# Expert 0 ahead of the norm's factor, one semaphore per image, tiles of two layers in turns

**Profiler page.** One profiled execution on the slowest core, in us unless ns is written; L12 is line 12 of the kernel. 1 busy time (PEld: TensorE's weight loads), 2 busy tenths in 40 slices (PEclk: granted clock), 3 DMA queues, 4 the chain that ended last, 5 costly groups with the idle time before them and its releaser, 6 DMA issues. The chain is left out here.

```text
span 550.8 us, 17976 instructions
## 1 busy us (share of the span) xinstructions
PE 495.4 (90%) x7888; PEld 370.5 (67%) x7888; DVE 343.8 (62%) x545; ACT 353.5 (64%) x658; POOL 27.5 (5%) x49
## 2 busy tenths in 40 slices
PE   3789999899999999999999999998889989989880
PEld 1279999899997766666756666567566666665560
DVE  4840002310027577767677666667869998999896
ACT  1233332333337888877887878868768778788666
POOL 0000000000000000000000000000010301203340
PEclk9999999999999999999999999999999999999995
DMA  8999987367000000000000000000000102112025
GB/s 338 415 420 386 334 317 302 143 228 316 1 1 4 4 3 2 2 4 1 4 2 2 4 2 2 2 3 4 1 4 2 62 20 77 42 40 79 26 91 190
DMA packets 12267, 53.45 MB, mean 97 GB/s; under 512 B 1176, under 2 KB 1432, under 8 KB 8096
## 3 DMA queue, kind: packets, MB, share of 16 engines
q1 hardware_dynamic: 12048, 52.19, 24.6%
q10 hardware_dynamic: 144, 0.13, 0.1%
HBM read 43.93 MB, written 8.39 MB: 95 GB/s over the span
## 5 line engine op out<-in xcount | busy, mean ns | idle before, releaser
L940 PEld LDWEIGHTS psum<-s_src,g_sb 128*64 128x64 f32 x2560 | 79.8, 138 | 31.8 <-issue 22.9
L1215 DVE TENSOR_TENSOR st<-arena 128x576 f32<-128x576 f32 x128 | 90.8, 751 | 0.8
L940 PE MATMUL psum<-s_src,g_sb 128*64 128x64 f32 x2560 | 88.7, 224 | 0.0
L917 PE MATMUL psum<-c2w,out 64*64 64x320 f32 x1024 | 85.1, 442 | 0.7 <-DVE arena L1296 0.7
L509 ACT ACTIVATE g_sb<-psum 128x640 f32<-128x640 f32 x128 | 83.3, 708 | 0.7 <-PE psum L917 0.6
L423 ACT ACTIVATE s_src<-psum,cst 128x128 f32<-128x128 f32 x128 | 36.4, 370 | 68.6 <-PE psum L778 68.5
L501 ACT ACTIVATE s_src<-psum 128x1152 f32<-128x1152 f32 x64 | 72.0, 1125 | 11.8 <-PE psum L896 11.8
L891 PEld LDWEIGHTS psum<-cst,st 128*128 128x128 f32 x512 | 55.0, 141 | 29.5 <-issue 23.3
L891 PE MATMUL psum<-cst,st 128*128 128x128 f32 x512 | 70.3, 280 | 3.6 <-issue 2.2
L778 PE MATMUL psum<-st,arena 128*128 128x128 f32 x512 | 60.5, 276 | 0.2 <-issue 0.2
L778 PEld LDWEIGHTS psum<-st,arena 128*128 128x128 f32 x512 | 59.4, 192 | 1.4 <-issue 0.5
(11 more groups left out here) (155 smaller groups left out, 614.8 us busy)
## 6 DMA issues: line engine op xcount, KB each, us to landing
arena<-in_w SPq DMA_DIRECT2D x32, 1024.0 KB, 7.7
x<-in_x SPq DMA_DIRECT2D x16, 512.0 KB, 10.3
out_y<-x SPq DMA_DIRECT2D x15, 512.0 KB, 3.1
c2w<-in_c2w SPq DMA_DIRECT2D x1, 640.0 KB
cst<-in_consts SPq DMA_DIRECT2D x1, 546.5 KB, 15.9
out_y<-x SPq DMA_DIRECT2D x2, 256.0 KB, 2.6
offw<-in_offw SPq DMA_DIRECT2D x2, 144.0 KB
c3w<-in_c3w SPq DMA_DIRECT2D x2, 128.0 KB
```

Of the source, the lines that this page charges most:

```text
L917: ins = mm(bank[(3, 6)[i] + h][tap * CB:(tap + 1) * CB, 0:GW], out1[r, c:c + PIX], c2w[r, l, tap, :], start=True, stop=True)
L940: ins = mm(bank[5][h * CB:(h + 1) * CB, c:c + PIX], g_sb[:, n % 2, i, h, j * CB:(j + 1) * CB], s_src[:, n % 2, chunk, i * PIX:(i + 1) * PI ...
L1215: dv.tensor_tensor(st[:, 2 * (n % 2) + h, :].rearrange("p (k a b) -> p k a b", k=TAPS, a=IMG_H), spread(hats[:, w % 4, h, q, 1], 3, full), ...
```

**Old kernel.**

| what | value |
|---|---|
| median of 3 runs | 551.44 us |
| profiled execution: its own time, its span | 552.86 us, 550.8 us |
| TensorE matmul busy | 495.4 us (90%) |
| VectorE busy | 343.8 us (62%) |
| ScalarE busy | 353.5 us (64%) |
| mean granted TensorE clock | 0.989 of full |
| mixtures | about 26 to 161 us |
| tile loop | about 163 to 524 us |

**Task.**

```python
# mixture (twice)
x_pool = x.mean(axis=(2, 3)); mu = x_pool.mean(-1); var = x_pool.var(-1)
x_norm = (x_pool - mu) / sqrt(var + EPS) * gamma + beta
logits = x_norm @ wg.T + bg
top_vals, top_idx = top_k(logits, 2); gate_w = softmax(top_vals)
combine = (one_hot(top_idx, 8) * gate_w[..., None]).sum(axis=1)
h = silu(einsum('bd,ehd->beh', x_norm, w1) + b1)          # 8 experts, hidden 1024
expert_out = einsum('beh,edh->bed', h, w2) + b2
x = x + einsum('bed,be->bd', expert_out, combine)[:, :, None, None]
# bottleneck (bn, then group norm): 256 -> 64 -> 64 -> 256 channels
out = relu(norm1(conv1x1(x, conv1_w)))
om = conv3x3(out, off_w) + off_b                          # 9 x, 9 y offsets, 9 masks
sampled = bilinear_sample(out, grid + off) * sigmoid(mask)
out = relu(norm2(einsum('bckij,ock->boij', sampled, w)))
x = relu(norm3(conv1x1(out, conv3_w)) + x)
```

**Patch.** In both mixtures expert 0's first product takes gamma times the centred input, with beta as a 129th column; the factor 1/std is multiplied into its result by VectorE, and SiLU reads that from SBUF. Expert 1's first weights follow ahead of expert 0's second. `g_ready` becomes one semaphore per image, and each wait names the image whose banks it wants; in some steps image 1 is copied first. Of the visits, the first five are layer 0, six are in turns and five are layer 1. The experts' output is added to x one visit sooner. The start of the loop is put in another order.

```diff
-VISITS = [(l, t) for l in range(2) for t in range(TILES)]
+AHEAD = TILES - 3
+VISITS = [(0, t) for t in range(AHEAD)]
+for i in range(TILES - AHEAD):
+    VISITS += [(1, i), (0, AHEAD + i)]
+VISITS += [(1, t) for t in range(TILES - AHEAD, TILES)]
...
+        XG_BANKS = ((0, 0, 3), (1, 3, 6), (6, 6, HT))
...
+        g_ready = [sem(f"g{i}_ready") for i in range(2)]
...
             def mixture(l):     # ScalarE
-                act.wait_ge(ve_ready, l + 1)
-                step(act.activation(rs[:, 3, :], rs[:, 0, :], ACT.Ln))
+                act.wait_ge(xc_ready, l + 1)
+                act.activation(xg[l][:, 1, 0:B], xc[:, 1, :], ACT.Copy, scale=gb[:, l, 0, 1:2]).then_inc(xg_ready, 1)
+                act.wait_ge(ln_var, l + 1)
+                act.activation(rs[:, 3, :], bank[7][:, 0:B], ACT.Ln, bias=cst[:, C_EPSX:C_EPSX + 1]).then_inc(log_ready, 1)
...
+                act.wait_ge(xr_ready, l + 1)
+                act.activation(xn[:, 1, :], xc[:, 1, :], ACT.Identity, bias=gb[:, l, 1, 1:2],
+                               scale=gb[:, l, 0, 1:2]).then_inc(xn_ready, 1)
...
-                for e in range(E):
+                for i, (_, lo, hi) in enumerate(XG_BANKS):
+                    act.wait_ge(zr_ready, 3 * l + i + 1)
+                    for ht in range(lo, hi):
+                        ins = act.activation(h_t[:, 0, ht, :], h_t[:, 0, ht, :], ACT.Silu, bias=b1x[:, ht:ht + 1])
+                        if ht % 4 == 3:
+                            ins.then_inc(z_free, 1)
+                for e in range(1, E):
...
                 if n + 1 < STEPS:     # ScalarE, in the loop
                     evac_s(n + 1)
-                    evac_g(n + 1, 0)
-                    evac_g(n + 1, 1)
+                if 0 < n < STEPS - 1:
+                    for i in (1, 0) if u1 is not None and q >= 2 or a1 is not None and q == 3 else (0, 1):
+                        evac_g(n + 1, i)
...
-                    keep_warm(5, 14)     # TensorE, in mixture
-                pe.wait_ge(xn_ready, l + 1)
+                def first_expert():
+                    g = l * E
+                    pe.wait_ge(beta_in, NL)
+                    pe.wait_ge(xg_ready, 2 * (l + 1))
+                    pe.wait_ge(ld_w1[g % SLOTS], 16 * (g // SLOTS + 1))
+                    if l == 0:
+                        pe.wait_ge(raw_ready, TILES - 2)
+                    else:
+                        pe.wait_ge(z_free, 2 * (g - 2) + 2)
+                    for b, lo, hi in XG_BANKS:
+                        for ht in range(lo, hi):
+                            c = (ht - lo) * (B + 1)
+                            for k in range(KD):
+                                ins = mm(bank[b][:, c:c + B + 1], w1r[g % SLOTS][:, k, ht * P:(ht + 1) * P],
+                                         xg[l][:, k, :], start=k == 0, stop=k == KD - 1)
+                        ins.then_inc(zx_done if lo == 0 else z_done, 1)
...
+                first_expert()
+                pe.wait_ge(xn_ready, 2 * (l + 1))
+                for k in range(KD):
+                    ins = mm(bank[7][:, D:D + E], xn[:, k, :], wg[:, l, k, :], start=k == 0, stop=k == KD - 1)
+                ins.then_inc(logits_done, 1)
+                first_weights(1, 0)
+                first_weights(1, 1)
                 for e in range(E - 1):
-                    first_weights(e, 0)
-                    (logits of e == 0)
-                    first_weights(e, 1)
+                    if e > 1:
+                        first_weights(e, 0)
+                        first_weights(e, 1)
                     second_weights(e)
...
             off_conv(0, 0)     # TensorE, start of the loop
-            products(0)
+            products(0, [0])
             om_turn(0)
-            pe.wait_ge(g_ready, 1)
+            products(0, [1])
+            pe.wait_ge(g_ready[0], 1)
             off_conv(1)
-            keep_warm(5, 5)
+            keep_warm(5, 3)
+            turn(0)
             pe.wait_ge(om_t_ready, 1)
+            turn_ninth(0)
+            products(1)
+            pe.wait_ge(s_ready, 1)
             om_turn(1)
-            turn(0)
-            pe.wait_ge(om_t_ready, 2)
-            turn_ninth(0)
-            keep_warm(5, 6)
...
-                if a1 is not None and q != 2 or u1 is not None and q >= 2 or q == 1:
-                    pe.wait_ge(g_ready, min(2 * n + 4, 2 * STEPS))
+                if a1 is not None and q != 2 or u1 is not None and q >= 2:
+                    pe.wait_ge(g_ready[1], min(n + 2, STEPS))
...
                 if q == 1 and v + 2 < len(VISITS):
+                    pe.wait_ge(g_ready[0], n + 2)
                     off_conv(v + 2)
...
+                def scale_hidden(i, done, count):     # VectorE
+                    b, lo, hi = XG_BANKS[i]
+                    dv.wait_ge(done, count)
+                    v = bank[b][:, 0:(hi - lo) * (B + 1)].rearrange("p (t n) -> p t n", n=B + 1)
+                    dv.tensor_tensor(b1x[:, lo:hi].unsqueeze(2), v[:, :, B:B + 1],
+                                     b1[:, l, lo:hi].unsqueeze(2), ALU.add)
+                    dv.tensor_tensor(h_t[:, 0, lo:hi, :], v[:, :, 0:B], spread(rs[:, 2, :], 1, [P, hi - lo, B]),
+                                     ALU.mult).then_inc(zr_ready, 1)
...
-            distance(1)     # VectorE, start of the loop
...
                     weights(n + 2)
+                    if v == 0:
+                        distance(1)
...
-                    if tile_of(v, 0) is not None:
-                        add_ffn(tile_of(v, 0), 0)
+                    if v == 0:
+                        add_ffn(0, 0)
+                    elif tile_of(v + 1, 0) is not None:
+                        add_ffn(tile_of(v + 1, 0), 0)
```

More of the change, by code:

```diff
@@ L51 @@
 C_EPS = C_TRI + E * E
-C_HALF = C_EPS + 1
+C_EPSX = C_EPS + 1
+C_HALF = C_EPSX + 1
 C_END = C_HALF + 2 * TILE_IMGS
@@ L89, in constant_table @@
     t[:, C_EPS] = EPS
+    t[:, C_EPSX] = EPS * PIX * PIX
     t[:, C_LN:C_LN + P] = 1.0 / D
@@ L219, in build_program @@
         gate7 = in_st(B)
+        b1x = in_st(HT)
+        xg = [v[:, 0:KD * (B + 1)].rearrange("p (k b) -> p k b", k=KD) for v in (xc2[:], sq[:])]
+        XG_BANKS = ((0, 0, 3), (1, 3, 6), (6, 6, HT))
         ffn = sb("ffn", [P, KD, B])
@@ L245, in build_program @@
         pool_ready, xn_ready = sem("pool_ready"), sem("xn_ready")
+        xc_ready, xg_ready, beta_in, log_ready, xr_ready, zx_done, zr_ready = (
+            sem(n) for n in ("xc_ready", "xg_ready", "beta_in", "log_ready", "xr_ready", "zx_done", "zr_ready"))
         ln_mean, ln_sq, ln_var, ve_ready, sd_ready = (sem(n) for n in ("ln_mean", "ln_sq", "ln_var", "ve_ready", "sd_ready"))
@@ L256, in build_program @@
         stored, x_in = sem("stored"), sem("x_in")
-        st_ready, t_done, s_ready, g_done, g_ready, f_done = (
-            sem(n) for n in ("st_ready", "t_done", "s_ready", "g_done", "g_ready", "f_done"))
+        st_ready, t_done, s_ready, g_done, f_done = (
+            sem(n) for n in ("st_ready", "t_done", "s_ready", "g_done", "f_done"))
+        g_ready = [sem(f"g{i}_ready") for i in range(2)]
         off_done, om_ready, om_t_done, om_t_ready, e_ready, d_ready, abs_ready, hat_ready, masked = (
@@ L262, in build_program @@
                              "abs_ready", "hat_ready", "masked"))
-        first_d, first_abs, first_hat, first_masked = (sem(n) for n in ("first_d", "first_abs", "first_hat", "first_masked"))
+        first_om, first_d, first_abs, first_hat, first_masked = (
+            sem(n) for n in ("first_om", "first_d", "first_abs", "first_hat", "first_masked"))
         FIRST, REST = slice(0, 2), slice(2, QUADS)
@@ L366, in scales3 @@
                 ins.then_inc(LB.z_scale, 1)
+            po.wait_ge(ld_cst, 16)
+            for l in range(NL):
+                po.tensor_copy(xg[l][:, :, B:B + 1], gb[:, l, 1, :].unsqueeze(2)).then_inc(beta_in, 1)
             l5, l6 = TILES - 3, TILES - 2
@@ L405, in mixture @@
             def mixture(l):
-                act.wait_ge(ve_ready, l + 1)
-                step(act.activation(rs[:, 3, :], rs[:, 0, :], ACT.Ln))
+                act.wait_ge(xc_ready, l + 1)
+                act.activation(xg[l][:, 1, 0:B], xc[:, 1, :], ACT.Copy, scale=gb[:, l, 0, 1:2]).then_inc(xg_ready, 1)
+                act.wait_ge(ln_var, l + 1)
+                act.activation(rs[:, 3, :], bank[7][:, 0:B], ACT.Ln, bias=cst[:, C_EPSX:C_EPSX + 1]).then_inc(log_ready, 1)
+                act.wait_ge(log_ready, l + 1)
                 act.activation(rs[:, 1, :], rs[:, 3, :], ACT.Exp, scale=-0.5).then_inc(sd_ready, 1)
+                act.wait_ge(xr_ready, l + 1)
+                act.activation(xn[:, 1, :], xc[:, 1, :], ACT.Identity, bias=gb[:, l, 1, 1:2],
+                               scale=gb[:, l, 0, 1:2]).then_inc(xn_ready, 1)
                 if l == 0:
@@ L453, in om_evac @@
                     act.wait_ge(om_t_done, w - 1)
-                for h in range(2):
+                for h in range(2 if w > 0 else 1):
```

(97 more changed lines are left out.)

**After the run.** Change in run time: -2.7%.

The changed kernel takes 536.7 us (median of 4 runs, 536.66 to 536.86) against 551.78 us for the kernel before in the same session: ratio 0.9725, 95% interval 0.9713 to 0.9737, 15.1 us less. Forecast were 534 us, 526 to 542.

A forecast was written before the change was run, and what follows sets the result against it. TensorE's in-order queue was taken to bound where the change acts, VectorE only late in the loop with layer 1 tiles alone. 551.4 - 6.8 - 8 - 2 - 1 = 533.6, rounded up to 534 us, range 526 to 542.

The forecast's parts named there:

- the two large causes: TensorE's in-order queue: filling its idle time in the mixtures (-6.8 us) and removing its waits for g_sb copies (-8 us).
- two terms that gave nothing: In the loop: -2 us for VectorE's other stalls with tiles in turns, and -1 us for the shorter start.
- Mixtures, -6.8 forecast: Expert 1's first weights fill the SiLU wait after expert 0's early start: 3.6 us less in layer 1, 3.2 in layer 0.
- -8 of 11.3 us forecast: Loop: a semaphore per image and image 1 copied first remove most g_sb waits; ScalarE's load returns some.
- Tiles in turns, -2 for VectorE's stalls: Loop: turns spread layer 1's VectorE work, so saved waits can show where VectorE bound; its other stalls shrink by 2 us.
- The feared way to the other side: Six mixed visits each grow 3.5 us from late g_sb copies, about 555 us; slower by over 0.3% was given 0.03.
- Start of the loop, -1: Loop start without two groups of throw-away products and with one distance moved: estimated 1 us less.

**Why the prediction was right, and where a term was off.**

The time lies in the range, 2.7 us above the forecast, and the two large causes were right: TensorE's in-order queue bound both places, and its idle times were what could be had. The main cause of the gain is the pair of edits in the mixtures: by themselves, with the places of TensorE's program kept, they took the kernel from 552.6 to 543.3 us, 9.4 us. The second is that each wait for a copy of `g_sb` names the image it needs, and that this image is copied first: putting both back cost 7.3 us. The two sum to 16.7; the measured gain is 15.1. That the forecast came so near is partly luck: the mixtures gave 2.6 us more than forecast, which nearly makes up for 3 us forecast for two terms that gave nothing.

- **Mixtures, -6.8 forecast: mechanism right, size low.** The forecast was that expert 0's second weights start when they did, and that only the time of expert 1's first weights, moved ahead of them, is saved. In the trace of the second mixture the output of the first is followed by expert 0's second weights after 10.6 us instead of 12.2, and expert 1's 3.6 us are saved on top: 5.1 us there, 4.0 in the first mixture, 9.1 together. The early start and the new order need each other. With the new order alone the gain is 3.8 us, since only 1.6 us a mixture stood idle; with expert 1's first weights put back in the changed kernel, so that the early start stands alone, the mixtures end no sooner than before and the kernel takes 549.45 us, since SiLU is waited for 3.66 us and the clock falls to 0.50 behind that wait.
- **TensorE's waits for ScalarE's copies of the products (`g_sb`), -8 of 11.3 us forecast: right.** The 11.3 us were read from one half of the loop for conv1 and from the other for the two others; over the whole loop the waits were 13.9 us, and they fell to 2.5. With image 0 always copied first and the offset convolution waiting for both images again, the kernel took 7.3 us more, about 6.5 where the clock did not fall.
- **Tiles in turns, -2 for VectorE's stalls: wrong.** The step that failed is that VectorE binds in layer 1's visits and that spreading its work lets the saved waits show there too. With the order of the visits put back the kernel took 536.67 us, the same as with turns, with VectorE as busy as 19.05 of 20 us, and the saved waits for `g_sb` showed in layer 1's half (4.5 us shorter) as in layer 0's (4.6). A share of 95% was taken for a bound. TensorE's stalls for VectorE, of which 2 us were to go, rose from 7.3 to 9.4 us in the changed kernel: those for the sums fell, those for the centring of conv3's output rose by more. The feared way to the other side, each mixed visit 3.5 us longer for ScalarE's double work, did not come either: turns or not, the time is the same.
- **Start of the loop, -1: wrong in sign in the trace.** From the second mixture's output to the first offset copy of the loop proper (the one in the first visit's third step) it takes 25.1 us instead of 23.8, of which 1.82 us is one gap put down to issue in the first offset convolution. Whether the new order of the start gains anything beside that gap was not tried.
- **Not in the forecast: TensorE's program has places that cost time.** TensorE's idle time in which it waits for nothing that the profile shows ("issue") is 5.3 us over the loop after, 2.2 before. The mixtures' part alone shows the size that this can have: it ends the mixtures 9.6 us sooner and takes 549.2 us, 2.9 less than before, as the untouched loop grew by 5.8. Putting 24 products that nobody reads at the start, the number that had been taken out (48 matmuls and 48 weight loads in the trace), gave 543.3 us. The gaps belong to places and not to moments: in the changed kernel and in the variants with the images joined, with the order of visits put back and with expert 1 put back, the gap lies ahead of the same last 11 matmuls of the first offset convolution, at 157.6 to 157.7 us in three of them and at 168.3 in the last.

The profile has a row that bears on this: a queue of kind "instruction" with 63 packets and 1.03 MB in every one of these kernels, 16 KB a packet. The Trainium skill, page "Runtime: NRT & Kernel Launch", section "Instruction fetch mechanics", says that each engine's instructions are streamed in blocks of 16 KiB (256 instructions) and that crossing into the next costs little, "mostly hidden". The size of the packets agrees; the cost does not here, where single gaps are 1.8 to 2.1 us, and the measurement decides.

The traces show that the gaps lie at such crossings. The changed kernel's trace has 16,093 instructions of TensorE (matmuls, weight loads, semaphore instructions); that is 62.9 blocks of 256, to 63 packets. Numbered in order, the first instruction behind each of its six gaps in the loop is number 2241, 2497, 4033, 8385, 10177 and 14529, all whole multiples of 256 apart; in all eight traces the same holds for each of the 37 gaps. The gap from 155.75 to 157.57 us lies over the end of a packet, which is under way from 154.89 to 156.21 us. For each of the 18 gaps of 0.8 us and more, TensorE goes on 1.2 to 1.6 us behind the end of such a packet.

Most crossings cost nothing: six of 55 in the changed kernel's loop do. What sets most of those apart is pace. The median block of the loop took 7.1 us; ahead of four of the six gaps, the three of over 1 us among them, TensorE had gone through the block in 1.6 to 1.9 us; in all traces that is so, with under 2 us, for 27 of the 37. Small products do that: the offset convolution is 288 instructions in 2.04 us. In the kernel with the 24 products at its start a crossing still falls into the first offset convolution, but the block ahead of it began 5.6 us earlier, before that convolution, and there is no gap. That TensorE waits for the packet itself is inferred from places and times; no run held a packet back.

The three parts do not add up exactly: 9.4 + 7.3 - 15.1 leaves 1.6 us. The changed kernel has 3.1 us more of issue in its loop than before, and up to 0.8 us of the 7.3 is the slow clock of some runs. How much the start of the loop and the spread of the runs before (550.7 to 553.8 us) add stays open.

**What to carry to other kernels.**

A wait in an in-order queue is worth filling only as far as it reaches: look for the pair of edits of which one makes work available and the other puts it into the wait, and expect less from the two apart than from both together. Where one signal covers two buffers, give each its own and serve the one first that is wanted first. When an edit that plainly shortens one stage does not shorten the kernel, compare the "issue" time of the stages that were not edited: in a TensorE program that got shorter, the crossings of its blocks of 256 instructions fall elsewhere, also behind a stretch of small products, and some products that nobody reads, at a quiet place, can move them out again.

**What the runs showed of the hardware.**

- TensorE stood still for up to 2.1 us inside a run of small products with no wait in the program, always at the same instruction of the same program, also when that was reached 10.7 us later. All 37 such gaps in the loops of eight traces lie whole multiples of 256 TensorE instructions apart, 27 of them behind a block that was gone through in under 2 us where the median block took 7. Moving the program by 24 products (48 matmuls and 48 weight loads in the trace) removed those of the first offset convolution.
- An idle time of 3.66 us was followed by 3.4 us at a granted clock of 0.50 (1.2 GHz); the idle time of 1.64 us at the same place in the kernel before was not (its 16 products took 3.69 us, as in the changed kernel without idle time). But the length of one idle time does not tell alone: in the loop the clock also fell, for 3.4 us, behind gaps of 1.42, 1.50 and 1.86 us, and did not behind ones of 1.82 and 2.06 us.
- VectorE busy 19.05 of 20 us did not set the pace of its stretch: the stretch got 4.5 us shorter when TensorE's waits for ScalarE's copies went.
